# The end of a fused attention and feed-forward kernel rebuilt: normalised blocks, last sums, reciprocals and down products

**Profile.** How to read it: one execution, slowest core, us unless ns; L and a number is a source line. 1 busy time by engine, 2 the same in 40 slices (tenths; PEclk the granted TensorE clock), 3 DMA queues, 4 the chain that set the end, 5 groups by cost and what they waited for, 6 DMA issues and landing times.

```text
span 1800.5 us, 26574 instructions
## 1 busy us (share of the span) xinstructions
PE 1695.4 (94%) x9080; PEld 785.2 (44%) x9080; DVE 1136.4 (63%) x1612; ACT 720.0 (40%) x919; POOL 1356.2 (75%) x697
## 2 busy tenths in 40 slices
PE   4899996999799999999999999999999999999987
PEld 2899995666333333333333333333333333333335
DVE  6994556555656666756665665666566567666661
ACT  4000002333345545545444554454445454445442
POOL 5885334111389999989988998998899899899990
PEclk8999997999699999999999999999999999999999
DMA  2001000000000010001001000100100010010001
GB/s 71 36 19 36 28 25 18 18 27 9 6 4 4 4 28 3 7 4 27 4 3 30 4 7 4 27 4 3 30 4 4 7 27 4 3 27 4 3 1 47
DMA packets 22704, 28.00 MB, mean 16 GB/s; under 512 B 4144, under 2 KB 16688, under 8 KB 22576
## 3 DMA queue, kind: packets, MB, share of 16 engines
q1 hardware_dynamic: 22144, 26.17, 5.2%
q10 hardware_dynamic: 432, 0.21, 0.0%
HBM read 17.85 MB, written 4.33 MB: 12 GB/s over the span
## 4 chain that ended last, share of the span: by engine, by line
PE 74%; DVE 15%; issue 7%; POOL 2%; ACT 1%; DMA 0%; DVEq 0%; SPq 0%; POOLq 0%; ACTq 0%
PE ps L1243 21%; PE ps L1205 11%; PE ps L1209 10%; PE ps L1223 8%; DVE cmax L877 5%; PE ps L1143 3%; PE ps L1046 2%; PE ps L1087 2%; PE ps L1079 2%; DVE qlm L890 2%; PE ps L1259 2%; PE ps L1096 2%; DVE osum L918 2%; PE ps L1273 2%; PE ps L1150 1%
## 5 line engine op out<-in xcount | busy, mean ns | idle before, releaser
L474 POOL TENSOR_TENSOR acc<-acc,pr 128x1024 f32<-128x1024 f32 x384 | 911.8, 2374 | 105.2 <-ACT pr L584 75.7
L877 DVE TENSOR_REDUCE cmax<-ps 128x1 f32<-128x1024 f32 x512 | 626.0, 1223 | 453.6 <-PE ps L1223 451.6
L584 ACT ACTIVATE pr<-ps 128x1024 f32<-128x1024 f32 x512 | 496.7, 1021 | 568.5 <-PE ps L1209 568.5
L1243 PE MATMUL ps<-pr,vt 128*64 128x512 f32 x2048 | 497.0, 605 | 12.5 <-DVE osum L898 12.5
L1205 PE MATMUL ps<-qhh,khl 128*128 128x512 f16 x1024 | 394.5, 385 | 5.8 <-issue 5.4
L1209 PE MATMUL ps<-qlm,kh 65*128 65x512 f16 x1024 | 392.8, 384 | 0.0
L1243 PEld LDWEIGHTS ps<-pr,vt 128*64 128x64 f32 x2048 | 129.6, 136 | 213.1 <-issue 176.0
L1223 PE MATMUL ps<-khh,qhh 64*128 64x512 f16 x1024 | 202.3, 392 | 17.5 <-DVE cmax L877 17.3
L1223 PEld LDWEIGHTS ps<-khh,qhh 64*128 64x128 f16 x1024 | 49.6, 93 | 309.9 <-DVE cmax L877 174.6
L1205 PEld LDWEIGHTS ps<-qhh,khl 128*128 128x128 f16 x1024 | 100.5, 98 | 160.0 <-issue 67.3
L474 POOL TENSOR_TENSOR acc<-pr 128x1024 f32<-128x1024 f32 x64 | 150.3, 2348 | 8.8 <-ACT pr L584 8.8
(11 more groups left out here) (164 smaller groups left out, 1875.8 us busy)
## 6 DMA issues: line engine op xcount, KB each, us to landing
share<-inverses SPq DMA_DIRECT2D x16, 512.0 KB, 5.8
qhh<-qhh SPq DMA_DIRECT2D x64, 64.0 KB, 1.9
scratch<-ukk SPq DMA_DIRECT2D x4, 768.0 KB, 4.7
sub<-scratch SPq DMA_DIRECT2D x32, 96.0 KB, 2.3
ew<-in_ew SPq DMA_DIRECT2D x24, 128.0 KB, 2.1
x<-in_x SPq DMA_DIRECT2D x4, 256.0 KB, 4.6
out<-x SPq DMA_DIRECT2D x4, 256.0 KB, 2.1
wq<-in_wq SPq DMA_DIRECT2D x1, 512.0 KB, 5.3
```

The lines of the kernel that those rows point to most:

```text
L474: nc.gpsimd.tensor_tensor(acc[:, c % 2, :, :], first, pr[:, j, :, :], ALU.add).then_inc(pool_acc, 1)
L584: nc.scalar.activation(pr[:, j, :, :], ps[:, 2 * (j % 2):2 * (j % 2) + 2, :], ACT.Exp).then_inc(p_ready, 1)
L877: V.tensor_reduce(cmax[:, c % 2, i // 2, i % 2:i % 2 + 1], ps[:, at:at + 2, :].rearrange("p b c -> p (b c)"), AX.X, ALU.max).then_inc(mx_f ...
L1243: last = mm(ps[DK * a:DK * (a + 1), OB, :], vt[:, t, :], pr[:, t // 2, a, :], start=(t < 2), stop=(t >= KT - 2))
```

**Starting point.**

| what | us |
|---|---|
| median time of three runs | 1801.55 |
| the profiled execution's own time | 1802.34 |
| its span | 1800.5 |
| TensorE matmul busy | 1695.4 (94%) |
| GpSimd busy | 1356.2 (75%) |
| VectorE busy | 1136.4 (63%) |
| ScalarE busy | 720.0 (40%) |
| from the last value product's end to the span's end | 1743.8 to 1800.5 |
| TensorE busy in 1744.0 to 1752.3, granted clock | 1.96, 0.67 |
| TensorE busy in 1763.5 to 1766.2 | 0.00 |
| granted clock in 1766.2 to 1771.5 | 0.68 |
| four transposes of a normalised block, L1019 (in the chain) | 0.45 |

**Computes.**

```python
def reference(...):
    x = L0_attn_x
    x = x + _L0_attn_ref(_layernorm(x), ...)          # delta-rule memory, 16 heads of 8
    x = x + _L0_ffn_ref(_layernorm(x), ...)           # 8 experts, top 2
    x = x + _L1_attn_ref(_layernorm(x), Wq, bq, Wk, bk, Wv, bv, Wo, bo)
    x = x + _L1_ffn_ref(_layernorm(x), W1, b1, W2, b2)
    return x

def _L1_attn_ref(x, Wq, bq, Wk, bk, Wv, bv, Wo, bo):
    q = (x @ Wq + bq).reshape(B, S, H, DK)
    k = x @ Wk + bk
    v = x @ Wv + bv
    w = softmax(einsum('bshd,btd->bhst', q, k) / sqrt(DK))
    out = einsum('bhst,btd->bshd', w, v).reshape(B, S, H * DV)
    return out @ Wo + bo

def _L1_ffn_ref(h, W1, b1, W2, b2):
    return relu(h @ W1 + b1) @ W2 + b2
```

**Change tried.**

`closing(turn)` is true in heads 56 to 63. In heads 56 to 58 VectorE makes the row statistics of blocks 0 to 2, in heads 57 to 59 GpSimd makes their `rstd` and VectorE normalises them, and in heads 58 to 60 TensorE transposes them and ScalarE copies them to `xnT`. All of this stood in and behind head 63 before. In head 63 GpSimd adds only steps 1 to 5 and does not fold; `sum_columns` makes the sums from the two halves of `acc` and the four parts of `pr` of steps 6 and 7. The last group's reciprocals are spread by matmuls against broadcast columns of `ident`, two rows of heads at a time, into two banks, and VectorE multiplies `osum` by these. The last projection goes to bank 5. `ffn_down` has `j` outermost, so it waits for one ReLU at a time, and block 3's normalising comes before the adding of block 1's result.

```diff
--- before.py
+++ after.py
@@ -236,6 +236,12 @@
 
             return min(2, ALL - 1 - (HEADS * turn + c)) if isinstance(turn, int) else 2
 
+        def closing(turn):
+
+            return isinstance(turn, int) and turn == NB - 1
+
+        SUMMED = 5
+
         def head_rows(c):
             return slice(DK * (c % 2), DK * (c % 2) + DK)
 
@@ -317,7 +323,6 @@
             double_query(0, 0)
             double_query(0, 1)
             attention(sp, head)
-            share_reciprocals(ALL // GROUP - 1)
             for b in range(NB):
                 sp.wait_ge(fo_added, b + 1 + FREE["fo_added"])
                 sp.dma_start(ov[:, TPB * b:TPB * (b + 1), :], x[:, TPB * b:TPB * (b + 1), :]).then_inc(y_out, 16)
@@ -486,14 +491,14 @@
                                         ALU.add).then_inc(b2_added, 1)
 
             def head(turn, c):
+                sum_probabilities(turn, c, (1, 2))
+                if closing(turn) and 1 <= c % GROUP < NB:
+                    rsqrt_rows(4, c % GROUP - 1)
                 if follow(turn, c):
-                    sum_probabilities(turn, c, range(1, ADDS + 1))
+                    sum_probabilities(turn, c, range(3, ADDS + 1))
+                    fold(turn, c)
                 else:
-                    sum_probabilities(turn, c, (1, 2))
-                    for b in range(NB - 1):
-                        rsqrt_rows(4, b)
-                    sum_probabilities(turn, c, range(3, ADDS + 1))
-                fold(turn, c)
+                    sum_probabilities(turn, c, range(3, SUMMED + 1))
 
             attention(pool, head)
             for b in range(NB - 1):
@@ -590,10 +595,10 @@
                 nc.scalar.activation(osum[head_rows(c), (c // GROUP) % 2, (c % GROUP) // 2, :], ps[0:DK, OB, :],
                                      ACT.Copy).then_inc(o_copied, 1)
 
-            def save_outT(group):
+            def save_outT(group, src=SM):
 
                 act.wait_ge(pj_psum, group + 1)
-                nc.scalar.activation(outT[:, :], bank(SM), ACT.Copy).then_inc(ot_ready, 1)
+                nc.scalar.activation(outT[:, :], bank(src), ACT.Copy).then_inc(ot_ready, 1)
 
             def head(turn, c):
                 after = follow(turn, c)
@@ -611,6 +616,8 @@
                 exp_step(turn, c, 5)
                 if c >= GROUP and c % GROUP == 6:
                     save_outT(group)
+                if closing(turn) and 2 <= c % GROUP <= NB:
+                    copy_xnT(4, c % GROUP - 2, SM)
                 exp_step(turn, c, 6)
                 exp_step(turn, c, 7)
                 if after:
@@ -633,17 +640,19 @@
             place_max(0, 0)
             attention(act, head)
             save_output(0, ALL - 1)
-            for b in range(NB - 1):
-                copy_xnT(4, b)
-            for n in range(NB):
-                if n == NB - 1:
-                    copy_xnT(4, n, OB)
-                if n == 1:
-                    save_outT(ALL // GROUP - 1)
+
+            def relu(n):
                 for j in range(NF):
                     act.wait_ge(ff_psum, n * NF + j + 1)
                     nc.scalar.activation(ffT[:, n % 2, j, :], bank(j), ACT.Relu,
                                          bias=b1[:, j:j + 1]).then_inc(ff_ready, 1)
+
+            relu(0)
+            save_outT(ALL // GROUP - 1, 5)
+            relu(1)
+            copy_xnT(4, NB - 1, OB)
+            relu(2)
+            relu(3)
 
 
         @block.vector
@@ -932,11 +941,6 @@
                 i = c % GROUP
                 earlier_group = turn * 2 + c // GROUP - 1
                 parity = (c // GROUP - 1) % 2
-                if after == 0:
-
-                    dve.wait_ge(wo_added, ALL // GROUP - 2)
-                    for b in range(NB - 1):
-                        row_stats(4, b)
                 if after:
                     pair_max(turn, c + 1, 2)
                 if c % 2 == 0 and after > 1:
@@ -965,9 +969,11 @@
                 if after > 1:
                     pair_max(turn, c + 2, 0)
                     pair_max(turn, c + 2, 1)
-                if after == 0:
-                    for b in range(NB - 1):
-                        normalise(4, b)
+                if closing(turn) and 1 <= i < NB:
+                    normalise(4, i - 1)
+                if closing(turn) and i < NB - 1:
+                    dve.wait_ge(wo_added, ALL // GROUP - 2)
+                    row_stats(4, i)
 
             for n in range(MPAIRS):
                 pair_max(0, 0, *FIRST[n], n)
@@ -997,13 +1003,15 @@
             add_denominators(0, ALL - 1)
             invert(last_group)
             for k in range(PAIRS):
-                normalise_pair(last_group, 1, k)
+                dve.wait_ge(spread, k + 1)
+                dve.wait_ge(o_added, last_group * GROUP + 2 * k + 2)
+                V.tensor_tensor(osum[:, 1, k, :], bank((SM, OB)[k % 2]), osum[:, 1, k, :], ALU.mult).then_inc(normed, 1)
             add_ffn(0)
             add_group(last_group, 1, NB - 1)
             dve.wait_ge(wo_added, last_group + 1)
             row_stats(4, NB - 1)
+            normalise(4, NB - 1)
             add_ffn(1)
-            normalise(4, NB - 1)
             add_ffn(2)
             add_ffn(3)
 
@@ -1244,13 +1252,17 @@
                               stop=(t >= KT - 2))
                 last.then_inc(pv_done, 1)
 
+            def sum_columns(c, parts):
+                for k, part in enumerate(parts):
+                    for r in range(P // QW):
+                        last = mm(ps[r * QW:(r + 1) * QW, SM, 0:P], onehot[:, c % GROUP, :],
+                                  part[:, r * P:(r + 1) * P], start=(k == 0), stop=(k == len(parts) - 1))
+                last.then_inc(den_psum, 1)
+
             def denominators(turn, c):
 
                 pe.wait_ge(folded, turn * HEADS + c + 1)
-                for r in range(P // QW):
-                    last = mm(ps[r * QW:(r + 1) * QW, SM, 0:P], onehot[:, c % GROUP, :],
-                              acc[:, c % 2, 0, r * P:(r + 1) * P], start=True, stop=True)
-                last.then_inc(den_psum, 1)
+                sum_columns(c, [acc[:, c % 2, 0, :]])
 
             def project_group(group, parity):
 
@@ -1312,6 +1324,9 @@
                         project_group(group, parity)
                     else:
                         turn_group(group)
+                if closing(turn) and 2 <= i <= NB:
+                    pe.wait_ge(den_added, turn * HEADS + c)
+                    transpose_xn(4, i - 2, SM)
                 weigh_values(turn, c, 1)
                 if after:
                     max_pair(turn, c + 1, 7)
@@ -1324,6 +1339,8 @@
                     pe.wait_ge(ot_ready, group + 1)
                 elif c >= GROUP and i == GROUP - 1:
                     pe.wait_ge(wo_added, group + 1)
+                elif closing(turn) and 2 <= i <= NB:
+                    pe.wait_ge(xnT_ready, 3 * NB + i - 1)
                 elif c > 0:
                     pe.wait_ge(den_added, turn * HEADS + c)
                 elif after:
@@ -1367,40 +1384,62 @@
             for i in range(2):
                 max_pair(0, 1, i)
             attention(pe, head)
-            weigh_values(0, ALL - 1, QUADS - 1)
-            pe.wait_ge(p_ready, ALL * STEPS)
-            for b in range(NB - 1):
-                transpose_xn(4, b)
-            denominators(0, ALL - 1)
-
             last_group = ALL // GROUP - 1
 
             def ffn_up(n):
-                pe.wait_ge(xnT_ready, 3 * NB + (NB - 1 if n == 0 else n + 1))
+                pe.wait_ge(xnT_ready, 3 * NB + n + 1)
                 for j in range(NF):
                     pe.wait_ge(ff_ready, n * NF + j - 3 + FREE["ff_ready"])
                     mm(bank(j), w1[:, j * P:(j + 1) * P], xnT[:, n * BT:(n + 1) * BT], start=True,
                        stop=True).then_inc(ff_psum, 1)
 
             def ffn_down(n):
-                pe.wait_ge(ff_ready, n * NF + NF + FREE["ff_ready"])
                 pe.wait_ge(fo_added, n - 1 + FREE["fo_added"])
-                for t in range(TPB):
-                    for j in range(NF):
+                for j in range(NF):
+                    pe.wait_ge(ff_ready, n * NF + j + 1 + FREE["ff_ready"])
+                    for t in range(TPB):
                         last = mm(ps[:, 4 + n % 2, t * P:(t + 1) * P], ffT[:, n % 2, j, t * P:(t + 1) * P],
-                                  w2[:, j, :], start=(j == 0), stop=(j == NF - 1))
+                                  w2[:, j, :], start=(j == 0 and t == 0), stop=(j == NF - 1), skip_group_check=True)
                 last.then_inc(fo_psum, 1)
 
+            def spread_reciprocals(k):
+
+
+                if k == 0:
+                    pe.wait_ge(rden_ready, last_group + 1)
+                if k == 1:
+                    pe.wait_ge(o_added, ALL)
+                if k >= 2:
+                    pe.wait_ge(normed, last_group * PAIRS + k - 1)
+                for r in range(P // QW):
+                    for a in range(2):
```

(27 more changed lines are left out.)

**Estimate beforehand.** TensorE was taken to bound the kernel, pacing the heads and, by its own queue, setting the end: 12.7 us won in the tail less 5.0 lost in the heads, net 7.7, so 1801.55 becomes 1793.9 us, range 1790.0 to 1797.5.

**After the run.** Change in run time: +0.29%.

The changed kernel took 1805.42 us (median of 12 runs, 1803.34 to 1811.49) against 1800.32 us of before (12 runs, 1798.29 to 1803.70): a ratio of 1.0029, 95% interval 1.0018 to 1.0040. It is slower by about 5 us, where 7.7 us less were forecast. The profiled execution took 1803.49 us with a span of 1801.6, so it lies near the fast end of the changed kernel's runs.

A forecast was written before the change was run, and what follows sets the result against it.

The forecast's parts named there:

- The tail: After the last value products at 1743.8 us: both waits go, matmuls end at 1784.5 instead of 1797.2, 12.7 us won.
- the six parts of sums: Last sums on TensorE after the last value products: six parts at 0.36 us, 2.2 in all.
- a pair of spreads: Reciprocals spread by TensorE near the end: four spreads of eight small matmuls, about 1.05 us each (an estimate), 4.2 together.
- up products and the projection: TensorE's queue after the last value products: four up products and one projection at 3.45 us each, 17.2 together.
- down products: TensorE's queue after the last value products: four down products at 3.84 us each, 15.4 together.
- the price of normalising in VectorE's queue: At boundaries of heads 56 to 60: 1.1 us beside 1.5 of stats, where VectorE had 1.28 idle before the next maximum.
- 3.3 us of delay: Heads 56 to 60: VectorE's work exceeding about 1.2 us delays maximum matmuls by about 0.2, 1.6, 1.3 and 0.2.
- 5.0 us of loss: In the heads: 1.4 us of transposes, 3.3 of delayed maximum matmuls, 0.3 of earlier waits for sums and ScalarE's copies.
- way to a slower kernel: VectorE's 7.8 us, copies' 1.8 and rsqrts' 3.0 become TensorE waits beside 1.4, tail clock drops: about 1803; slower, chance 0.04.
- the transposes: Three transposes that lay in GpSimd's shadow now cost TensorE, which paces the heads, 1.4 us.

**Why the prediction was wrong.**

**The tail was right.** The forecast was that the wait for GpSimd's last sums and the reciprocals' way through DRAM would fall away, that TensorE's own queue would then set the end, and that 12.7 us would be won. Won were 14.0: from the last value product to the end of the span 42.7 us against 56.7, at a granted clock of 1.00 against 0.88. The single terms came out as 1.45 for the six parts of sums (2.2 forecast), 1.9 for a pair of spreads (2.1), 3.44 to 3.63 for up products and the projection (3.45), 3.57 to 3.77 for down products (3.84).

**The step that failed** is the price of normalising in VectorE's queue. Each block was put at 1.1 us, beside 1.5 of row statistics, and from that came 3.3 us of delay and 5.0 us of loss for the last heads. The blocks took 4.3 to 5.4 us, and the heads lost 18.0: with 14.0 us won behind them instead of 12.7, that made 1805.42 of the 1793.9 us forecast. That VectorE's surplus delays the maxima, whose banks are single, was forecast and is what happened. What the forecast lacked is that GpSimd's adds lengthen the normalising: its length was taken from block 3's, which runs while GpSimd is idle. A single normalising instruction takes 0.33 alone and up to 2.38 in these heads, and every one of over 1 us ends within 0.1 us of the end of an add or fold of GpSimd.

**The main cause of the slowdown** is this: the normalising of blocks 0 to 2 was moved to where GpSimd adds with few pauses (busy for 122.9 of these heads' 133.6 us before), and there VectorE's `TENSOR_SCALAR` from SBUF to SBUF is held until GpSimd's current add or fold is over. From head 56's row sums to head 63's TensorE took 151.6 us against 133.6. With four stats instructions of the same data in place of the normalising they took 137.2, and the kernel 1793.15 us (ratio 0.9946). With the normalising kept and GpSimd's adds cut to 8 columns in four heads they took 135.5, a block was normalised in 1.11 us, and the kernel took 1789.16 us (0.9932). One takes away the victim, the other what holds it, and both give back 14 to 16 of the 18.0 us.

**TensorE's clock made it dearer.** Behind waits for VectorE of 4.04, 5.14 and 2.88 us, one in each of the three heads that normalise a block, the granted clock was 0.72, 0.56 and 0.66 in stretches of 5 to 7.5 us behind them, a mix of the levels of 2.4 and 1.2 GHz. Behind the longest, score products came 0.43 us apart instead of 0.22, and a quarter of the value products took 2.81 us instead of 1.87. Over these heads TensorE was busy for 139.0 us at a clock of 0.95. With the stats instructions in place it was 133.05 at 1.00, with the narrow adds 133.0 at 1.00, and before 131.2 at 1.00. So of the 18.0 us some 5.9 are the clock, some 1.8 the added transposes, and 10.2 more time in which TensorE stood still. No term of the forecast's sum had the clock in the heads; only its way to a slower kernel named a lower clock, in the tail.

**The evidence was there.** The trace of before shows the same twelve instructions in head 63 in 11.34 us, 3.8 a block, beside GpSimd's adds. A block alone takes 1.11, but the forecast took no price from these. The first five took 0.34 to 0.36 each, the first four while GpSimd made its rsqrts; of the seven beside the adds, four took 2.36 to 2.42, each until an add ended, and three took 0.34, one around each gap between two adds. There it cost nothing, because TensorE was waiting for GpSimd anyhow, and this is why the old place was the better one:

```profile
1737.13 11.34 DVE L674 TENSOR_SCALAR xn<-x,moments,rstd 128x128 f32<-128x128 f32 x12
...
1738.41 2.42 DVE L674 TENSOR_SCALAR xn<-x,moments,rstd 128x128 f32<-128x128 f32 x1
```

The Trainium skill, page "SBUF — State Buffer", section "Who interferes with whom", lists `tensor_scalar` among VectorE's operations that can enter modes of two ports, which use a port pair shared with GpSimd, and says that in such a mode whoever issues first gets the pair for the whole instruction and the other fully blocks. Beside adds and folds the traces agree: 0.33 us against up to 2.38, with ends at the ends of GpSimd's instructions. Beside the three rsqrts of 128x4 elements before, of 1.01 to 1.06 us each, they do not: two normalising instructions ran wholly inside the third one, in 0.34 each, and it was not longer. That the pair of ports is the cause is not shown by a run here; that GpSimd's wide adds and folds hold the instruction is. The same section says that a VectorE instruction with at most one SBUF input, outside the modes of two ports, does not contend; the stats instructions agree, with 0.27 to 0.30 us for all 64 in the changed kernel, those beside GpSimd's adds among them.

**The smaller terms held.** For the transposes 1.4 us were forecast; they take 3 x 0.59 = 1.8. What the added work costs without the hold-up is 1.9 us (narrow adds) to 3.6 us (stats repeated, with `var` still held up for 0.8 and 1.1). GpSimd's rsqrts stand in both of these kernels, so their cost lies within these few microseconds.

**The risk was named but priced low.** The forecast's strongest way to a slower kernel had all of VectorE's added work becoming TensorE's waits, and a slower clock in the tail, and gave 1803; a kernel slower by over 0.2% had a chance of 0.04. It used the undisturbed lengths too, so 1803 lying near 1805.42 does not make its reasons right: the clock fell in the heads and not in the tail.

**Not tried:** normalising the blocks in the heads on ScalarE, or with a VectorE instruction that GpSimd's adds do not hold. With the work on blocks 0 to 2 put back in and behind the last head, and the rest of the change kept, the kernel took 1794.43 us (0.9955), faster than before and than the change.

**What to carry to other kernels.**

Take the price of an instruction from a row with the same neighbours, not from one where the other engines rest: the same `TENSOR_SCALAR` was 0.33 us alone and up to 2.38 us beside GpSimd's adds. Beside a stream of long GpSimd adds, small VectorE instructions from SBUF to SBUF got through one or two per add, so a block's four cost about as much as two or three of GpSimd's instructions (4.3 to 5.4 us), whatever their own length. The row statistics, also from SBUF to SBUF, were not held, so the kind of instruction has to be looked up in a trace, too. Work whose slowness is hidden in a stretch that waits for something else should not be moved into a stretch where its engine's queue holds up the engine that paces.

**What the runs showed that had not been expected.**

- Where GpSimd's instructions stood close together (gaps of at most 0.08 us), one normalising instruction passed per add or fold: three of a block's four ended at 1653.4, 1654.7 and 1657.0, where GpSimd's ended at 1653.3, 1654.6 and 1656.9 (us from the span's start). Around gaps of 0.15 us between two adds a second one passed, in 0.34. Even an instruction of four columns was held so, 1.12 us instead of 0.17. GpSimd's own short rsqrts held none.
- Waits of 2.9 to 5.1 us on TensorE cost some 5.9 us more behind them in three heads, through granted clocks of 0.56 to 0.72; with waits of at most 1.5 us in the same heads it stayed at 1.00.
- Eight products that spread reciprocals (64 columns of weights, 128 moving) took 0.95 us, and put two trips through DRAM, 9.3 us from the first issue to the data, out of the way.
